# The last row tile's second product in two column halves

### What does this kernel compute?

```python
def lowprec_linear(x, w, b, m_bits, bk):
    xq = block_quant(x, m_bits, bk)
    wq = block_quant(w, m_bits, bk)
    return jnp.einsum('bsk,nk->bsn', xq, wq) + b
...
h = lowprec_linear(x, w_fc, b_fc, M_BITS_FC, BLOCK_K)        # 512 -> 2048
h = jax.nn.gelu(h, approximate=False)
return lowprec_linear(h, w_proj, b_proj, M_BITS_PROJ, BLOCK_K)  # 2048 -> 512
...
x = x + _L0_xattn_ref(...)
x = x + _L0_ffn_ref(_layernorm(x, axis=-1), ...)
```

### Which lines change?

For the last tile, the product is cut by output columns: each half of 256 columns goes into a bank of its own (4 and 5), starts with its own bias product and runs over all 16 chunks. Each half has its own sum on VectorE and its own store. The other tiles are as before.

```diff
+        LAST_BANKS = (4, 5)
...
-            for t in range(TILES - 4, TILES):
+            for t in range(TILES - 4, TILES - 1):
                 store(t)
-            sp.wait_ge(y_stored, 16 * TILES)
+            for part in range(2):
+                cols = slice(part * (D // 2), (part + 1) * (D // 2))
+                sp.wait_ge(y_ready, TILES + part)
+                sp.dma_start(out[(TILES - 1) * P:TILES * P, cols], x_all[:, TILES - 1, cols]).then_inc(y_stored, 16)
+            sp.wait_ge(y_stored, 16 * (TILES + 1))
...
-            for t in range(TILES - 3, TILES):
+            for t in range(TILES - 3, TILES - 1):
                 result(t)
+            for part in range(2):
+                cols = slice(part * (D // 2), (part + 1) * (D // 2))
+                dve.wait_ge(d_done, TILES + part)
+                nc.vector.tensor_tensor(x_all[:, TILES - 1, cols], bank[LAST_BANKS[part]][:, 0:D // 2],
+                                        x_all[:, TILES - 1, cols], ALU.add).then_inc(y_ready, 1)
...
+            def last_product(part):
+                t, cols = TILES - 1, slice(part * (D // 2), (part + 1) * (D // 2))
+                dst = bank[LAST_BANKS[part]][:, 0:D // 2]
+                pe.wait_ge(y_ready, TILES - 2)
+                nc.tensor.matmul(dst, pick[:, 1, :], b_rows[:, 1, cols], start=True, stop=False)
+                pe.wait_ge(hq_t_ready, 2)
+                for c in range(FC):
+                    last = nc.tensor.matmul(dst, hq_t[:, t % 2, c, :], wpj_t[:, c, cols],
+                                            start=False, stop=c == FC - 1)
+                last.then_inc(d_done, 1)
...
-            second_product(TILES - 1, 0)
-            second_product(TILES - 1, 1)
+            last_product(0)
+            last_product(1)
```

### What did one profiled run look like?

How to read it: one execution, slowest core, us unless ns; L and a number is a source line. 1 busy time by engine, 2 the same in 40 slices (tenths; PEclk the granted TensorE clock), 3 DMA queues, 4 the chain that set the end, 5 groups by cost and what they waited for, 6 DMA issues and landing times.

```text
span 197.8 us, 4077 instructions; the slowest of 8 cores (195.7 to 197.8 us)
## 1 busy us (share of the span) xinstructions
PE 179.8 (91%) x1092; PEld 125.7 (64%) x1092; DVE 149.2 (75%) x266; ACT 99.6 (50%) x253; POOL 133.8 (68%) x132
## 2 busy tenths in 40 slices
PE   5889959988979999997799899989989999999993
PEld 5879537866868798986588877754334444344451
DVE  1785898597695799978895945895989889877831
ACT  2047213558755375758576869334937345143040
POOL 6550555988995999999889345544489977936430
PEclk9999996999999999999999999999999999999999
DMA  5899999329999889997933700052228344293521
GB/s 151 206 300 346 319 292 302 118 57 255 265 190 332 300 203 231 256 297 180 173 63 64 45 0 2 0 56 53 55 55 100 61 108 89 80 111 96 159 106 55
DMA packets 42476, 30.31 MB, mean 153 GB/s; under 512 B 33678, under 2 KB 34775, under 8 KB 42455
## 3 DMA queue, kind: packets, MB, share of 16 engines
q1 hardware_dynamic: 42255, 30.00, 64.7%
q10 hardware_dynamic: 136, 0.03, 0.1%
q0 software_dynamic: 64, 0.03, 0.1%
HBM read 19.91 MB, written 2.12 MB: 111 GB/s over the span
## 4 chain that ended last, share of the span: by engine, by line
PE 49%; issue 15%; DVE 11%; POOL 8%; ACT 5%; DMA 5%; SPq 5%; DVEq 1%; ACTq 0%; POOLq 0%
PE psum L1047 12%; PE psum L1022 12%; POOL hid L388 6%; DMA x_all<-x 5%; PE psum L977 4%; SPq L253 3%; PE psum L966 2%; PE psum L937 2%; PE psum L934 2%; ACT prob L499 2%; PE psum L941 2%; POOL hq L391 2%; SPq L256 2%; PE psum L995 1%; PE psum L1000 1%
## 5 line engine op out<-in xcount | busy, mean ns | idle before, releaser
L466 POOL TENSOR_TENSOR hq<-hid,hmag 128x512 bf16<-128x512 f32 x24 | 24.8, 1047 | 18.7 <-DVE hid L796 18.7
L499 ACT ACTIVATE prob<-prob,nmx 128x77 f32<-128x77 f32 x128 | 34.0, 350 | 6.4 <-DVE nmx L688 6.4
L388 POOL TENSOR_TENSOR hid<-hid,hmag 128x1024 f32<-128x1024 f32 x16 | 30.6, 1914 | 6.1 <-DVE hmag L736 6.1
L391 POOL TENSOR_TENSOR hq<-hid,hmag 128x1024 bf16<-128x1024 f32 x16 | 30.7, 1917 | 2.6 <-POOL hid L388 0.5
L539 ACT ACTIVATE psum<-psum 128x512 f32<-128x512 f32 x32 | 18.4, 582 | 25.0 <-PE psum L1022 24.8
L1022 PE MATMUL psum<-wfc_t,xn 128*128 128x512 bf16 x128 | 30.3, 380 | 0.0
L1047 PE MATMUL psum<-wpj_t,prob 128*128 128x512 bf16 x128 | 29.1, 379 | 0.0
L977 PE MATMUL psum<-pairs 124*128 124x66 f32 (+1 forms) x160 | 20.8, 271 | 1.2 <-ACT pairs L507 1.1
L1047 PEld LDWEIGHTS psum<-wpj_t,prob 128*128 128x128 bf16 x128 | 12.5, 98 | 14.6
L977 PEld LDWEIGHTS psum<-pairs 124*128 124x128 f32 x160 | 19.5, 191 | 2.2 <-issue 2.0
L1022 PEld LDWEIGHTS psum<-wfc_t,xn 128*128 128x128 bf16 x128 | 11.5, 98 | 13.6 <-issue 2.3
(11 more groups left out here) (122 smaller groups left out, 354.2 us busy)
## 6 DMA issues: line engine op xcount, KB each, us to landing
bias_in<-bias SPq DMA_DIRECT2D x8, 616.0 KB, 6.3
hid<-w_fc SPq DMA_DIRECT2D x8, 512.0 KB, 10.3
hid<-w_proj SPq DMA_DIRECT2D x8, 512.0 KB, 4.9
x_all<-x SPq DMA_DIRECT2D x8, 256.0 KB, 7.4
out<-x_all SPq DMA_DIRECT2D x8, 256.0 KB, 2.3
wfc_t<-wk SPq DMA_DIRECT2D x1, 1024.0 KB, 9.6
wpj_t<-wq SPq DMA_DIRECT2D x2, 512.0 KB, 11.2
wfc_t<-wv SPq DMA_DIRECT2D x1, 1024.0 KB, 11.5
```

The lines of the kernel that those rows point to most:

```text
L388: nc.gpsimd.tensor_tensor(w, w, magic, ALU.add).then_inc(wchunk_sum, 1)
L391: nc.gpsimd.tensor_tensor(by_block(hq[:, c % 2, half], NB // 2), w, magic, ALU.subtract).then_inc(wchunk_q, 1)
L466: nc.gpsimd.tensor_tensor(by_block(hq[:, t % 2, part], XB), by_block(hid_slot[t % 3][:, part], XB), spread(hmag[:, t % 2, k * XB:(k + 1) * ...
L499: last = nc.scalar.activation(part, part, ACT.Exp, bias=nmx[:, t % 2, h:h + 1])
```

### What were the times without the change?

| | us |
|---|---|
| median of 3 runs | 199.56 |
| lowest, highest of the 3 | 199.0, 211.61 |
| the profiled execution's own time | 199.54 |
| its span on the slowest core (the other cores: from 195.7) | 197.8 |
| TensorE matmul busy | 179.8 (91%) |
| VectorE busy | 149.2 (75%) |
| GpSimd busy | 133.8 (68%) |
| ScalarE busy | 99.6 (50%) |

### What happened to the run time?

About level: a run takes 0.46% more time than it did.

| | before | after |
|---|---|---|
| ratio of the times, after to before | | 1.0046, 95% interval 1.0025 to 1.0067 |
| the same in us, of 199.89 us, the median of all runs before | | +0.92 (+0.50 to +1.34) |
| spans of the cores at full clock in the profiled execution | 195.7 to 197.8 | 197.1 to 198.5 |
| end of the last transposes on TensorE, mean of those cores | 190.04 | 190.04 |
| from there to the end of the span, each core | 6.81 to 6.90 | 7.61 to 7.69 |

The kernel became slower by half a per cent, clear of the measurement's uncertainty, but less than 2%.

A forecast was written before the change was run, and what follows sets the result against it. The prediction took the kernel's end as a serial tail: row tile 7's second product on TensorE, its sum, its store. +1.1 - 0.27 - 0.3 gave about +0.5 us, so 200.1 us, range 199.2 to 201.0 us.

The forecast's parts named there:

- the later start: Last tile's products on TensorE: they begin at about 192.2 us rather than 191.18, about 1.0 us lost.
- the 0.1 us of the forecast: Last tile on TensorE: the second bias product, which the column halves add, takes 0.1 us.
- the prediction had 1.1 us: End of TensorE's work in the tail: near 195.8 us, 1.1 us later, second bias product included.
- Weight loads: Last tile's products: 32 of 256 columns take 0.108 us each if the 98 ns weight loads stay hidden.
- The feared case of 201.5 us: Last tile's products: unhidden weight loads cost 32 times some tens of ns, kernel up to 201.5 us.
- What the halves give back: Behind the last products: last sum 0.69 to an estimated 0.42 us, 0.27 us saved; last store 0.3 us saved.
- 0.3 us was forecast: Last store, 128 KB instead of 256 KB: most of its 2.0 us fixed, 0.3 us saved.
- The strongest argument for a faster kernel: Last store: if its time follows its bytes, it gives back 1.0 us; kernel about 0.2 us sooner, 199.4 us.
- The sum of the forecast: Whole tail: +1.1 us for TensorE's later end, -0.27 us sum, -0.3 us store, about +0.5 us.

### Why was the prediction right?

**The outcome and its cause.** The prediction was 200.1 us, about half a microsecond slower; measured was a ratio of 1.0046 (1.0025 to 1.0067), about 0.9 us slower. The main cause is that the last tile's products now wait for the second evacuation of the hidden row. Before, the first eight products needed the first evacuated half alone and ran while ScalarE evacuated the second. In the change each column half runs over all sixteen chunks and waits for both evacuated halves ahead of its first chunk, so TensorE stands idle for 1.20 us at the end of the kernel, where nothing else is left to do. Adding this wait alone to the kernel before lengthened its tail, from the end of the last transposes to the end of the span, from 6.85 to 8.14 us; letting the first column half of the changed kernel begin with the first evacuated half, as before, shortened the tail from 7.66 to 6.77 us. The prediction put the wait down to the cut by columns itself, since each half runs over all chunks; the last of these measurements shows that the cut does not force it, and that the place of the wait in the program made it.

**The mis-sized term: the later start.** The prediction said that the products start later by the wait for the second evacuation, and put this at about 1.0 us; measured from start to start it is 1.24 us (1.29 us behind the transposes instead of 0.05 us). The wait was right and could be read off beforehand, since in the kernel before the second evacuation ends at 192.12 us, but both ends of the subtraction were a little off. The prediction took 191.18 us from the chain of waits as the start of the products. That is where the chain counts them from, the end of the bias product; on the timeline of the same core they start at 191.01 us, which makes the wait 0.17 us longer:

```profile
191.01 3.62 PE L1047 MATMUL psum<-wpj_t,prob 128*128 128x512 bf16 x16
```

And from the end of the evacuation to the first product it allowed 0.08 us, where the kernel after took 0.14 us. From the first start to the last end the products then take 0.15 us longer (3.78 for 3.63 us), close to the 0.1 us of the forecast: 0.11 us is the second half's bias product, and the rest agrees with the 0.04 us that narrow products cost when all 32 run without a wait. TensorE thus ended 1.39 us later (1.24 + 0.15), where the prediction had 1.1 us. With the wait alone added to the kernel before, the products also started 1.24 us later, and from their own start they took 3.61 us for 3.62 us: a pause does not make them longer.

The Trainium skill, "TensorE: Matmul & The Clock Gate", section "Step-by-step: what each phase is for", says why neighbouring products overlap: the draining of the array behind one hides behind the filling for the next only when they run back to back, and an isolated product shows it in full. In the trace the first of the sixteen starts 0.17 us before the end given for the bias product ahead of it; that end is modelled by the profile, so this is no independent test of the page.

**Weight loads.** The prediction took 32 products of 256 columns at 0.108 us each if the weight loads of 98 ns stay hidden. They do: with both halves placed behind the first evacuation the 32 took 3.51 us, 0.110 us each. The feared case of 201.5 us, with loads in the open, did not arise.

**What the halves give back.** The last sum shrank from 0.69 to 0.42 us, as estimated. From its end to the end of the span it is 0.32 us less on the core read here (0.31 us in the mean), where 0.3 us was forecast. That forecast took most of the store's time as fixed without a row that showed it, and came out; a store of 256 KB landed 2.0 us after its issue, one of 128 KB after 1.7 us. The strongest argument for a faster kernel was a store whose time follows its bytes, which would have given back 1.0 us; half the bytes gave back 0.3 us. The Trainium skill, "DMA: Bandwidth & Descriptors", section "Anatomy of one DMA — SWDGE (gpsimd) path", fits one DMA issued by GpSimd as a constant of about 2.0 us plus bytes at 436 GB/s; by that slope half of this store would save 0.3 us (an estimate from that page, which is about another way of issuing than this store's, from the SyncE queue). The saving agrees; the constant here is smaller, since the whole 128 KB store took 1.7 us.

**What is left open.** The sum of the forecast was +0.5 us; by the measured terms of the tail it is +1.39 - 0.27 - 0.31 = +0.81 us. The ratio says 0.92 us with an interval of 0.50 to 1.34 us, so nothing needs another cause, though an effect of some tenths of a microsecond ahead of the tail is not excluded: the work there ended at the same mean time, 190.04 us, in both kernels, but it scatters by about 2 us from core to core.

### What carries over to other kernels?

Before you cut the last product to let its result and store overlap, ask which dimension its inputs arrive in. Here they arrive in halves of the contraction. A cut by output columns makes every piece need the last input, and a wait put ahead of the whole first piece cost more (1.24 us) than the smaller sum and store returned (0.27 and 0.31 us). Put the wait where the input is first used, and both can be had: run all column pieces on the inputs that have arrived, then all on the rest; that order took the tail to 6.32 us, against 6.85 us before the change and 7.66 us with it. And take a start from the timeline: the chain of waits counts a product from the end of the one before it.

### What did the runs show of the hardware?

A pause of TensorE costs more than the idle time that the profile shows: with a wait added, TensorE stood idle for 1.09 us, and the sixteen products of 128 x 512 behind it started and ended 1.24 us later. In the unbroken stream the first of them starts about 0.16 us before the modelled end of the product ahead of it, and the pause takes this overlap away. The products themselves were as quick behind the pause as without one, 3.61 and 3.62 us, with the granted clock at full in both. Cutting products from 512 to 256 columns was all but free, 3.51 us for 32 against 3.47 us for 16, though the number of weight loads doubled. A store of half the bytes (128 for 256 KB, the same 128 rows) landed only 15% sooner, 1.7 for 2.0 us.
